# A transformer block in software pipeline: two fillings of the score banks for three, the block-diagonal copies on ScalarE, and new orders for every engine

## The chip, the cores and the metric

The kernel runs on one core of a Trainium2 chip. The metric is the device time of one execution in microseconds. The core has TensorE (matmuls; PE in the views, with PEld for its weight loads), VectorE (DVE), ScalarE (ACT), GpSimd (POOL) and SyncE (SP), which issues the DMAs. Each engine works through its own list of instructions in order, and the lists are tied together by semaphores alone.

## The reference, cut to what matters

x has 32 sequences of 256 tokens with 128 features. All is float32.

```
x = x + 0.5 * ffn(layernorm(x))                  # "ffn1"
x = x + block(layernorm(x))                      # attention and a gelu network
x = x + 0.5 * ffn(layernorm(x))                  # "ffn2", same weights

ffn(x)   = (silu(x Wg) * (x Wu)) Wd              # hidden 384, int weights / 127
block(x): h = layernorm(x) * w + b;  Q, K, V = h Wq, h Wk, h Wv    # 16 heads of 8
          Q, K rotated by position (cos, sin)
          P = softmax(Q K^T / sqrt(8) + mask)    # key s allowed where 0 <= t - s < 125
          x = x + (P V) Wo * ls1
          x + (gelu(layernorm2(x) W1 + b1) W2 + b2) * ls2          # hidden 512
```

## The kernel before, in words

**Tiling.** Work goes by pairs of sequences: 512 tokens, 16 pairs. Every pair goes through the same list of some 45 parts on TensorE (transposes of normalised inputs "lnT", the three gate and three up products of each ffn, the down products, four products for q, k and their rotated forms "qk", "v", scores, "pv", "wo", four "w1" groups and "w2"), and matching parts on the other engines.

**The orders.** Nothing is scheduled at run time. Five tuples (`PE_ORDER`, `VE_ORDER`, `SC_ORDER`, `POOL_ORDER`, `SP_ORDER`, lines 45 to 77) hold the parts of one pass of each engine. An entry `(lag, name, ...)` means: in pass k do this part for pair k - lag. `walk` (line 260) runs the passes, from 0 to 15 plus the largest lag of that engine. So a pass holds parts of several pairs at once: on TensorE lags 0 to 3, which makes 19 passes. Lags are relative to an engine's own pass count; pass k of VectorE is not at the same time as pass k of TensorE.

**Banks.** PSUM has eight banks. Four together are X (`bx`), for scores alone; one is O, for pv; three are D0, D1 and D2, for all else. `BANK` says which part uses which, and `before` (line 96) finds the part that used it last; a part on TensorE waits until that one's result has been read (`bank_free`, line 476).

**Scores.** Two halves (w = 0, 1: the two sequences of the pair), each cut into 8 blocks of 32 positions, with 4 groups of heads side by side in the four X banks, 512 columns each. They are computed twice. First "max": per block a mask and q k^T by `qblk` as weights; VectorE takes the row maxima ("mx", line 701). GpSimd turns these into small corrections ("nm"), TensorE transposes them ("nmT"), ScalarE copies them ("nmx"). Then "main": mask, correction and the transposed scores with `kblk` as weights; ScalarE takes the exponent ("exp", line 433). The blocks don't fit X at once: `MAX_UNITS` and `MAIN_UNITS` cut each half into three fillings of X, so X is filled and emptied 12 times per pass, one after the other: a filling waits for the reader of the one before.

**Copies.** `qblk` and `kblk` hold q and k with all but one of four head rows zeroed, so that 32 rows of weights give 128 rows of scores. Four instructions per half make them ("blkq", "blkk", line 689): a product of the 128 x 256 source with one column of `head_rows`, on VectorE.

**The SP queue.** Per pass: "vdma", 16 DMAs that spread the values into `vblk` (line 295, after ScalarE's "vx"), "load", the x of a later pair (line 283), "store", a result (line 300, after VectorE's "res" of ffn2). Each waits in the queue for the one before it. VectorE's "stat" of ffn1 (line 637) waits for the load, and stands in `VE_ORDER` right ahead of "x2" (line 681), which reads the bank of "w2".

Of the kernel before, what the change touches and what calls it, by code (L numbers as in the profile page):

```python
# [7 lines left out]
ACT = mybir.ActivationFunctionType  # L8
AX = mybir.AxisListType
# [6 lines left out]
B, T, D = 32, 256, 128  # L16
# [13 lines left out]
G, J, BLK = 4, 4, 32  # L30
NB = T // BLK
# [3 lines left out]
MAX_UNITS = ((0, 1, 2), (3, 4, 5), (6, 7))  # L35
MAX_FROM = (0, 0, 0, 0, 4, 36, 68, 100)
MAX_WIDE = (96, 96, 96, 156, 156, 156, 156, 156)
MAIN_UNITS = ((0, 1, 2), (3, 4), (5, 6, 7))
# [7 lines left out]
    (1, "qk", 1), (2, "main", 0, 1), (1, "qk", 2), (2, "nmT", 1), (0, "lnT", "ffn1"), (2, "main", 0, 2), (1, "qk", 3),  # L46
    (2, "main", 1, 0), (2, "pv", 0), (0, "gate", "ffn1", 0), (3, "lnT", "ffn2"), (2, "main", 1, 1), (0, "up", "ffn1", 0),
    (0, "gate", "ffn1", 1), (2, "main", 1, 2), (3, "gate", "ffn2", 0), (0, "gate", "ffn1", 2), (1, "max", 0, 0),
    (2, "pv", 1), (0, "up", "ffn1", 1), (3, "gate", "ffn2", 1), (3, "up", "ffn2", 0), (1, "max", 0, 1), (1, "v"),
    (0, "up", "ffn1", 2), (2, "wo"), (1, "max", 0, 2), (3, "gate", "ffn2", 2), (0, "down", "ffn1"), (3, "up", "ffn2", 1),  # L50
# [8 lines left out]
    (3, "blkk", 0), (3, "mx", 1, 2), (3, "blkk", 1), (0, "stat", "ffn1"), (4, "x2"), (2, "rot", 0), (2, "rot", 1),  # L59
    (4, "stat", "ffn2"), (2, "rot", 2), (2, "rot", 3), (2, "blkq", 0), (3, "norm", 0), (1, "sg", "ffn1", 0),  # L60
    (1, "mul", "ffn1", 0), (2, "blkq", 1), (2, "mx", 0, 0), (1, "sg", "ffn1", 1), (1, "sg", "ffn1", 2),
    (4, "sg", "ffn2", 0),
)
SC_ORDER = (
    (3, "lnx", "gelu"), (3, "lnh", "gelu"), (3, "gelu", 0), (3, "gelu", 1), (2, "nmx", 0), (1, "lnx", "attn"),
    (3, "gelu", 2), (3, "gelu", 3), (1, "lnh", "attn"), (2, "exp", 0, 0), (0, "lnx", "ffn1"), (2, "exp", 0, 1),
    (2, "nmx", 1), (2, "exp", 0, 2), (3, "lnx", "ffn2"), (0, "lnh", "ffn1"), (2, "exp", 1, 0), (0, "tanh", "ffn1", 0),
    (3, "lnh", "ffn2"), (2, "exp", 1, 1), (2, "exp", 1, 2), (3, "tanh", "ffn2", 0), (0, "tanh", "ffn1", 1),
    (0, "tanh", "ffn1", 2), (3, "tanh", "ffn2", 1), (1, "vx"), (3, "tanh", "ffn2", 2),
)  # L70
POOL_ORDER = (
    (2, "nm", 0), (0, "rs", "ffn1"), (3, "lo", "gelu"), (1, "rs", "attn"), (2, "nm", 1), (3, "ux"), (1, "lo", "attn"),
    (1, "add", 0), (3, "rs", "ffn2"), (2, "uu"), (0, "lo", "ffn1"), (3, "lo", "ffn2"), (1, "add", 1), (2, "rs", "gelu"),
)
SP_ORDER = (
    (3, "vdma"), (0, "load"), (4, "store"),
)
BANK = {
# [39 lines left out]
def build(nc, a):  # L118
    with ExitStack() as ctx:
# [9 lines left out]
        def count(name, per=1):  # L129
            return Count(ctx.enter_context(nc.semaphore(name)), per)  # L130
# [109 lines left out]
        max_full = count("max_full", 6)  # L240
        mx_done = count("mx_done", 6)
# [3 lines left out]
        main_full = count("main_full", 6)  # L245
        exp_done = count("exp_done", 6)
# [59 lines left out]
        def _(pool):  # L306
# [7 lines left out]
            def part(k, i, par, name, w=None):  # L314
                if name == "rs":
# [4 lines left out]
                    pool.wait_ge(xn_done[w].sem, xn_done[w].of(i - 2))  # L320
                    pool.tensor_tensor(minus_mean[w][:], mean, minus_one[:], ALU.mult)  # L321
# [43 lines left out]
                elif name == "nm":  # L365
                    n = 5 * w
                    pool.wait_ge(mx_done.sem, mx_done.of(i, 3 * w + 3))
                    pool.wait_ge(nmt_full.sem, nmt_full.of(i - 1, w + 1))
                    to = [nparts[w][:, :, :, J * c:J * c + J] for c in range(3)]
                    pool.tensor_tensor(e0[:], nm[w][:].unsqueeze(3).to_broadcast([P, NB, G, J]),  # L370
                                       minus_head.unsqueeze(1).unsqueeze(1).to_broadcast([P, NB, G, J]), ALU.mult)\
                        .then_inc(nm_done.sem, 1)
                    pool.wait_ge(nm_done.sem, nm_done.of(i, n + 1))
                    pool.tensor_copy(to[0], e0[:]).then_inc(nm_done.sem, 1)
                    pool.wait_ge(nm_done.sem, nm_done.of(i, n + 2))
                    pool.tensor_tensor(e1[:], e0[:], to[0], ALU.subtract).then_inc(nm_done.sem, 1)
# [8 lines left out]
        def _(sc):  # L385
            def part(k, i, par, name, w=None, c=None):
# [63 lines left out]
        def _(pe):  # L450
# [3 lines left out]
            def three_products(to, still, moving):  # L454
# [31 lines left out]
            def part(k, i, par, name, w=None, c=None):  # L486
# [117 lines left out]
        def _(ve):  # L604
# [26 lines left out]
            def part(k, i, par, name, w=None, c=None):  # L631
# [57 lines left out]
                elif name in ("blkq", "blkk"):  # L689
                    src, to, done = (qT, qblk, blkq_done) if name == "blkq" else (kT, kblk, blkk_done)  # L690
                    if name == "blkq":
                        ve.wait_ge(max_full.sem, max_full.of(i - 1, 3 * w + 3))
                        ve.wait_ge(r_done.sem, r_done.of(i, 1))
                    else:
                        ve.wait_ge(main_full.sem, main_full.of(i - 1, 3 * w + 3))
                        ve.wait_ge(r_done.sem, r_done.of(i, 2))
# [81 lines left out]
```

## Time and profile before

| | us |
|---|---|
| median of 3 runs | 960.46 (952.69 to 960.6) |
| the profiled execution | 959.92 |
| its span, first to last instruction | 958.1 |
| PE busy | 832.7 (87%) |
| DVE busy | 606.8 (63%) |
| ACT busy | 447.0 (47%) |
| POOL busy | 423.9 (44%) |

Matmuls overlap, so PE's busy time says that something is in the array and not that it runs at its peak; its mean granted clock was 0.934 of full speed. Shares of the span are averages over stretches with different limits, so what a pass costs is read from stretches of one pass.

### The profile page before, as it was taken

The numbers are of one execution on the slowest core, as the hardware profiler recorded it, in microseconds if no ns is written. First come the engines' busy times: TensorE is split into PE (matmuls) and PEld (weight loads), VectorE is DVE, ScalarE is ACT, GpSimd is POOL, SyncE is SP. The second block draws the span as 40 slices with busy tenths as digits, with TensorE's granted clock in tenths as the row PEclk, the third lists the DMA queues.
The fourth block names the chain that finished last, engine by engine and source line by source line (L and its number), as shares of the span: only waits on it lengthen the run. The fifth ranks groups of instructions, "written<-read, shape, count | busy, mean of one in ns | idle before, by whom it ended". The sixth has DMA issues, their size and how long they took to land.

```text
span 958.1 us, 30660 instructions
## 1 busy us (share of the span) xinstructions
PE 832.7 (87%) x12992; PEld 676.0 (71%) x12992; DVE 606.8 (63%) x1265; ACT 447.0 (47%) x720; POOL 423.9 (44%) x746
## 2 busy tenths in 40 slices
PE   2478899898998989899898989989898899998874
PEld 2356678686786868678686868768687777776753
DVE  5384758575674857567485755848575685957232
ACT  2215273636455363645536364453636447363431
POOL 5334463525454352546435254553526455362311
PEclk9788999999997999999798998999899999999887
DMA  3000100101000010100001010000101000000000
GB/s 132 11 17 9 24 2 2 35 3 35 3 20 17 2 35 2 35 3 21 16 2 35 3 35 3 19 19 2 34 2 35 3 18 8 16 11 18 9 12 11
DMA packets 55623, 17.20 MB, mean 18 GB/s; under 512 B 37696, under 2 KB 54848, under 8 KB 55488
## 3 DMA queue, kind: packets, MB, share of 16 engines
q1 hardware_dynamic: 55488, 15.25, 6.6%
q8 instruction: 104, 1.70, 0.7%
q14 instruction: 31, 0.25, 0.1%
HBM read 6.84 MB, written 4.19 MB: 12 GB/s over the span
## 4 chain that ended last, share of the span: by engine, by line
PE 60%; POOL 11%; issue 10%; DVE 7%; SPq 6%; ACT 4%; DMA 2%; POOLq 0%; ACTq 0%; DVEq 0%
PE bo L576 9%; PE D L506 9%; PE D L456 8%; PE D L458 6%; PE D L457 5%; SPq L295 5%; PE bx L564 5%; PE bx L536 5%; PE D L492 3%; DVE nm L707 3%; POOL u L356 3%; PE D L586 2%; PE bx L531 2%; PE bx L554 2%; PE D L521 2%
## 5 line engine op out<-in xcount | busy, mean ns | idle before, releaser
L707 DVE TENSOR_REDUCE nm<-bx 128x12 f32<-128x1152 f32 (+2 forms) x96 | 157.5, 1640 | 30.8 <-PE bx L536 30.5
L440 ACT ACTIVATE pT<-bx 128x1872 f32<-128x1872 f32 (+2 forms) x96 | 117.5, 1224 | 61.0 <-PE bx L564 60.7
L423 ACT ACTIVATE th<-D 128x512 f32<-128x512 f32 x96 | 54.5, 598 | 177.2 <-PE D L458 176.4
L321 POOL TENSOR_TENSOR minus_mean_gelu<-mv_gelu,minus_one 128x4 f32<-128x4 f32 x16 | 3.2, 201 | 228.1 <-DVE mv_gelu L645 228.1
L576 PE MATMUL bo<-pT,vblk 128*32 128x156 f32 (+4 forms) x2048 | 100.7, 275 | 0.0
L712 DVE RECIPROCAL rden<-bo 128x256 f32<-128x256 f32 x32 | 56.3, 1758 | 67.1 <-PE bo L576 67.1
L576 PE MATMUL bo<-pT,fconst 128*32 128x156 f32 (+4 forms) x2048 | 94.4, 268 | 0.0
L506 PE MATMUL D<-wdown,act 128*128 128x128 f32 x768 | 91.8, 276 | 1.9 <-DVE act L661 1.9
L506 PEld LDWEIGHTS D<-wdown,act 128*128 128x128 f32 x768 | 89.8, 193 | 4.1 <-DVE act L661 2.9
L564 PE MATMUL bx<-qT,kblk 32*128 32x156 f32 (+4 forms) x2048 | 92.6, 313 | 0.0
L536 PE MATMUL bx<-kT,qblk 32*128 32x156 f32 (+1 forms) x2048 | 79.9, 283 | 0.0
L564 PEld LDWEIGHTS bx<-qT,kblk 32*128 32x128 f32 x2048 | 79.5, 211 | 0.0
L661 DVE TENSOR_TENSOR act<-th,D 128x512 f32<-128x512 f32 x96 | 64.5, 684 | 20.6 <-PE D L458 20.0
L686 DVE TENSOR_TENSOR rot<-D,fconst 128x512 f32<-128x512 f32 x64 | 42.7, 681 | 53.7 <-PE D L458 53.7
L456 PE MATMUL D<-hT_attn,wqk 128*128 128x512 f32 x64 | 34.7, 542 | 47.2 <-DVE x L681 40.7
L637 DVE BATCH_NORM_STATS2 stats_ffn<-x_in 128x6 f32<-128x128 f32 x64 | 13.9, 280 | 95.9 <-DMA x_in<-in_x 95.9
L536 PEld LDWEIGHTS bx<-kT,qblk 32*128 32x128 f32 x2048 | 74.0, 187 | 0.0
L492 PE MATMUL D<-ident,xn 128*128 128x128 f32 x256 | 48.1, 319 | 29.8 <-ACT xn L396 29.6
L654 DVE SCALAR_TENSOR_TENSOR th<-th,D 128x512 f32<-128x512 f32 x96 | 61.5, 677 | 16.5 <-ACT th L423 16.3
L576 PEld LDWEIGHTS bo<-pT,vblk 128*32 128x32 f32 x2048 | 66.8, 138 | 6.6 <-issue 4.0
L346 POOL TENSOR_TENSOR hT_back<-full_back,hT_back 128x512 fp32r<-128x512 f32 x32 | 40.9, 1278 | 65.4 <-ACT hT_back L415 54.4
L364 POOL TENSOR_TENSOR qT<-rot 128x512 f32<-128x512 f32 x16 | 20.4, 1276 | 104.0 <-DVE rot L686 104.0
(131 smaller groups left out, 1921.1 us busy)
## 6 DMA issues: line engine op xcount, KB each, us to landing
x_in<-in_x SPq DMA_DIRECT2D x16, 256.0 KB, 3.0
vblk<-vn SPq DMA_DIRECT2D x256, 16.0 KB, 1.8
out_y<-x SPq DMA_DIRECT2D x16, 256.0 KB, 2.3
bconst<-in_bconst SPq DMA_DIRECT2D x1, 575.0 KB, 4.6
w<-in_w SPq DMA_DIRECT2D x2, 256.0 KB, 5.8
wqkv<-in_wqkv SPq DMA_DIRECT2D x1, 320.0 KB, 3.5
fconst<-in_fconst SPq DMA_DIRECT2D x1, 276.0 KB, 4.1
gate_i<-in_w_gate SPq DMA_DIRECT2D x1, 192.0 KB, 2.5
```

The source lines that it names most:

```text
L440: sc.activation(pT[w][:, :, at:at + wide], bxv[:, :, 0:wide], ACT.Exp, scale=HD ** -0.5).then_inc(exp_done.sem, 1)
L456: pe.matmul(to, still[0], moving[0], start=True, stop=False)
L458: return pe.matmul(to, still[0], moving[1], start=False, stop=True)
L492: mm = pe.transpose(to[:, t * P:(t + 1) * P], xn[SIDE[w]][:, t], ident[:])
L506: mm = pe.matmul(to[:, t * D:(t + 1) * D], act[SIDE[w]][:, n, t * P:(t + 1) * P], wdown[:, n], start=(n == 0), stop=(n == CH - 1))
L536: mm = pe.matmul(bxv[:, g, to:to + MAX_WIDE[b]], qblk[w][rows_of(g), b].rearrange("p j t -> p (j t)"), kT[par][rows_of(g), first:first + M ...
L564: mm = pe.matmul(bxv[:, g, to:to + n], kblk[w][rows_of(g), b].rearrange("p j t -> p (j t)"), qT[par][rows_of(g), w * T + b * BLK:w * T + b ...
L576: mm = pe.matmul(bo[rows_of(g), half * T + b * BLK:half * T + b * BLK + n], still, pT[w][:, g, at:at + n], start=(b == 0 and half == 0), s ...
L654: ve.scalar_tensor_tensor(t, t, 1.0, bd[BANK["gate", w, c]][:], ALU.add, ALU.mult).then_inc(sg_done[w].sem, 1)
L661: ve.tensor_tensor(act[SIDE[w]][:, c], th[SIDE[w]][:, (CH * par + c) % 2], bd[BANK["up", w, c]][:], ALU.mult)\
L707: ve.tensor_reduce(nm[w][:, blocks[0]:blocks[-1] + 1].rearrange("p b g -> p g b"), bxv[:, :, 0:wide].rearrange("p g (b c) -> p g b c", b=l ...
L712: ve.reciprocal(rden[:], bo[:, T:2 * T]).then_inc(rden_done.sem, 1)
```

## The change

Blocks are put into two fillings of X in place of three, with narrower max blocks (64, 64, 96, 128 for the first four, where it was 96, 96, 96, 156). The maxima of a filling whose blocks differ in width are taken by one reduction per run of equal widths: four in the first filling, one in the second. "blkq" and "blkk" go from VectorE to ScalarE, as an activation Copy with the column of `head_rows` as scale. All five orders and the banks are new. TensorE's lags go to 4 (20 passes), SP's queue is vdma, store, load. One wait is added ahead of "rs" on GpSimd, on that part's own count of the pair before.

```diff
-MAX_UNITS = ((0, 1, 2), (3, 4, 5), (6, 7))
+MAX_UNITS = ((0, 1, 2, 3, 4), (5, 6, 7))
+MAX_RUNS = (((0, 1), (2,), (3,), (4,)), ((5, 6, 7),))
 MAX_FROM = (0, 0, 0, 0, 4, 36, 68, 100)
-MAX_WIDE = (96, 96, 96, 156, 156, 156, 156, 156)
-MAIN_UNITS = ((0, 1, 2), (3, 4), (5, 6, 7))
+MAX_WIDE = (64, 64, 96, 128, 156, 156, 156, 156)
+MAIN_UNITS = ((0, 1, 2), (3, 4, 5, 6, 7))
...
 PE_ORDER = (
...
+    (3, "main", 0, 0), (4, "w1", 0), (4, "w1", 1), (4, "w1", 2), (4, "w1", 3), (2, "qk", 3), (1, "gate", "ffn1", 0),
+    (4, "w2"), (3, "nmT", 1), (3, "main", 0, 1), (1, "gate", "ffn1", 1), (1, "up", "ffn1", 0), (1, "gate", "ffn1", 2),
+    (3, "main", 1, 0), (3, "pv", 0), (3, "main", 1, 1), (1, "up", "ffn1", 1), (1, "up", "ffn1", 2), (4, "lnT", "ffn2"),
+    (2, "max", 0, 0), (1, "down", "ffn1"), (4, "gate", "ffn2", 0), (4, "gate", "ffn2", 1), (4, "up", "ffn2", 0),
+    (3, "pv", 1), (2, "v"), (2, "max", 0, 1), (4, "gate", "ffn2", 2), (3, "wo"), (1, "lnT", "attn"), (2, "max", 1, 0),
+    (4, "up", "ffn2", 1), (4, "up", "ffn2", 2), (1, "qk", 0), (0, "lnT", "ffn1"), (4, "down", "ffn2"), (2, "max", 1, 1),
+    (2, "nmT", 0), (3, "lnT", "gelu"), (1, "qk", 1), (1, "qk", 2),
 )
 VE_ORDER = (
...
+    (2, "sg", "ffn1", 1), (2, "sg", "ffn1", 2), (4, "norm", 0), (2, "mul", "ffn1", 1), (2, "mul", "ffn1", 2),
+    (3, "mx", 0, 0), (2, "res", "ffn1"), (2, "stat", "attn"), (5, "sg", "ffn2", 0), (5, "mul", "ffn2", 0),
+    (5, "sg", "ffn2", 1), (4, "norm", 1), (3, "mx", 0, 1), (5, "sg", "ffn2", 2), (4, "u2"), (4, "stat", "gelu"),
+    (5, "mul", "ffn2", 1), (5, "mul", "ffn2", 2), (3, "mx", 1, 0), (2, "rot", 0), (5, "res", "ffn2"), (3, "mx", 1, 1),
+    (2, "rot", 1), (2, "rot", 2), (2, "rot", 3), (0, "stat", "ffn1"), (1, "sg", "ffn1", 0), (4, "x2"), (4, "stat", "ffn2"),
+    (1, "mul", "ffn1", 0),
 )
 SC_ORDER = (
...
+    (3, "nmx", 1), (3, "exp", 0, 1), (1, "tanh", "ffn1", 1), (2, "blkq", 0), (3, "exp", 1, 0), (1, "tanh", "ffn1", 2),
+    (4, "lnx", "ffn2"), (3, "exp", 1, 1), (4, "lnh", "ffn2"), (2, "blkq", 1), (4, "tanh", "ffn2", 0), (2, "blkk", 0),
+    (4, "tanh", "ffn2", 1), (2, "blkk", 1), (2, "vx"), (1, "lnx", "attn"), (4, "tanh", "ffn2", 2), (1, "lnh", "attn"),
+    (0, "lnx", "ffn1"), (0, "lnh", "ffn1"), (3, "lnx", "gelu"), (2, "nmx", 0), (3, "lnh", "gelu"), (3, "gelu", 0),
+    (3, "gelu", 1), (3, "gelu", 2), (3, "gelu", 3), (2, "exp", 0, 0), (0, "tanh", "ffn1", 0),
 )
 POOL_ORDER = (
...
+    (5, "lo", "ffn2"), (2, "rs", "attn"), (2, "lo", "attn"), (4, "rs", "gelu"), (3, "nm", 0), (4, "lo", "gelu"),
+    (1, "lo", "ffn1"), (3, "nm", 1), (2, "add", 0), (4, "ux"), (4, "rs", "ffn2"), (2, "add", 1), (0, "rs", "ffn1"),
+    (2, "uu"),
 )
 SP_ORDER = (
-    (3, "vdma"), (0, "load"), (4, "store"),
+    (4, "vdma"), (6, "store"), (0, "load"),
 )
 BANK = {
...
+    ("main", 0, 0): "X", ("w1", 0): "D0", ("w1", 1): "D2", ("w1", 2): "D1", ("w1", 3): "D0", ("qk", 3): "D2",
+    ("gate", "ffn1", 0): "D1", ("w2",): "D0", ("nmT", 1): "D2", ("main", 0, 1): "X", ("gate", "ffn1", 1): "D0",
...
@@ def build, GpSimd, "rs"
+                    pool.wait_ge(rs.sem, rs.of(i - 1))
...
@@ def build, ScalarE
+                elif name in ("blkq", "blkk"):
+                    src, to, done = (qT, qblk, blkq_done) if name == "blkq" else (kT, kblk, blkk_done)
...
+                    for j in range(J):
+                        ins = sc.activation(to[w][:, :, j], src[par][:, w * T:(w + 1) * T].rearrange("p (b t) -> p b t", b=NB),
+                                            ACT.Copy, scale=head_rows[:, j:j + 1])
+                    ins.then_inc(done.sem, 1)
@@ def build, VectorE
-                    for j in range(J):
-                        ins = ve.tensor_scalar(to[w][:, :, j], src[par][:, w * T:(w + 1) * T].rearrange("p (b t) -> p b t", b=NB),
-                                               head_rows[:, j:j + 1], None, ALU.mult)
-                    ins.then_inc(done.sem, 1)
                 elif name == "mx":
...
-                    wide = sum(MAX_WIDE[b] for b in blocks)
-                    ve.tensor_reduce(nm[w][:, blocks[0]:blocks[-1] + 1].rearrange("p b g -> p g b"),
-                                     bxv[:, :, 0:wide].rearrange("p g (b c) -> p g b c", b=len(blocks)), AX.X, ALU.max)\
-                        .then_inc(mx_done.sem, 1)
+                    for run in MAX_RUNS[c]:
+                        at, wide = MAX_AT[run[0]] - MAX_AT[blocks[0]], MAX_WIDE[run[0]]
+                        ins = ve.tensor_reduce(nm[w][:, run[0]:run[-1] + 1].rearrange("p b g -> p g b"),
+                                               bxv[:, :, at:at + wide * len(run)].rearrange("p g (b c) -> p g b c", c=wide),
+                                               AX.X, ALU.max)
+                    ins.then_inc(mx_done.sem, 1)
```

The counts of `max_full`, `mx_done`, `main_full` and `exp_done` go from 6 to 4 per pair with it. The arithmetic of the rest is as it was.

## Rows read from the trace of the kernel before

**Rows 1.** Windows: from:to, length, busy us of PE, PEld, DVE, ACT, POOL; clock, DMA
```profile
157.95:213.57 55.62, 50.35 (x814) 41.26 (x814) 37.15 (x79) 27.77 (x45) 26.05 (x46) 0.97 0.07 17
...
436.08:493.13 57.05, 52.91 (x815) 43.00 (x814) 37.28 (x78) 27.88 (x45) 26.04 (x46) 0.91 0.07 16
773.96:824.32 50.36, 48.82 (x815) 40.21 (x814) 36.55 (x71) 27.72 (x45) 26.05 (x46) 1.00 0.06 13
824.32:875.32 51.00, 46.66 (x824) 38.16 (x823) 37.18 (x73) 26.16 (x41) 25.78 (x48) 1.00 0.06 13
875.32:958.10 82.78, 61.04 (x756) 48.39 (x756) 27.70 (x58) 30.45 (x45) 20.16 (x34) 0.84 0.06 14
```
**Rows 2.** TensorE's timeline at one wait: start, us, what, [idle before <-releaser]
```profile
461.81 0.79 PE L456 MATMUL D<-hT_attn,wqk 128*128 128x512 f32 x1 [3.67 <-DVE x L681]
```
**Rows 3.** Busy time by window, the stretch right after that wait
```profile
461.81:470.50 8.69, 8.69 (x102) 6.38 (x106) 4.83 (x16) 3.69 (x8) 7.31 (x13) 0.50 0.01 4
```
**Rows 4.** The chain of waits that ended at it: start, us, what
```profile
444.34 0.70 DVE x L671
...
456.57 2.93 DMA x_in<-in_x
```
**Rows 5.** The SP queue's timeline between: start, us, what
```profile
445.54 10.94 SPq L295 DMA_DIRECT2D vblk<-vn  x16
```
**Rows 6.** Who waited for whom: us in total, times, longest
```profile
DVE stats_ffn L637 <- DMA x_in<-in_x: 95.9, 13, 8.6
```
**Rows 7.** VectorE's groups by form: count, busy us, mean ns, idle before
```profile
L707 DVE TENSOR_REDUCE nm<-bx 128x12 f32<-128x1872 f32 x32 | 67.5, 2108 | 6.6 <-PE bx L536 6.6
L698 DVE TENSOR_SCALAR qblk<-qT,fconst 128x256 f32<-128x256 f32 x128 | 57.3, 507 | 0.0
L698 DVE TENSOR_SCALAR kblk<-kT,fconst 128x256 f32<-128x256 f32 x128 | 44.5, 409 | 0.0
L707 DVE TENSOR_REDUCE nm<-bx 128x12 f32<-128x1152 f32 x32 | 43.4, 1357 | 20.4 <-PE bx L536 20.2 <-POOL nparts L380 0.2
```
**Rows 8.** ScalarE's groups by form and one of GpSimd, the same columns
```profile
L440 ACT ACTIVATE pT<-bx 128x1872 f32<-128x1872 f32 x32 | 55.4, 1732 | 5.4 <-PE bx L564 5.2
L423 ACT ACTIVATE th<-D 128x512 f32<-128x512 f32 x96 | 54.5, 598 | 177.2 <-PE D L458 176.4
L440 ACT ACTIVATE pT<-bx 128x768 f32<-128x768 f32 x32 | 26.0, 813 | 49.9 <-PE bx L564 49.9
L346 POOL TENSOR_TENSOR hT_attn<-full_attn,hT_attn 128x512 fp32r<-128x512 f32 x16 | 20.3, 1268 | 11.2 <-ACT hT_attn L418 11.2
L418 ACT ACTIVATE full_back<-D,cols 128x512 f32<-128x512 f32 x16 | 12.4, 777 | 24.6 <-PE D L492 24.6
L432 ACT ACTIVATE nmT<-D 128x256 bf16<-128x256 f32 x32 | 12.3, 384 | 55.4 <-PE D L544 55.4
```
**Rows 9.** ScalarE's timeline: start, us, what, [idle before <-releaser]
```profile
446.38 1.28 ACT L445 ACT_TABLE_LOAD   x1 [3.19 <-PE D L458]
447.67 1.27 ACT L445 ACTIVATE act<-D,cols 128x512 f32<-128x512 f32 x2
...
449.10 1.65 ACT L396 ACTIVATE xn<-x,shift_attn,lnr 128x128 f32<-128x128 f32 x4
```
**Rows 10.** The chain of waits where TensorE runs without a wait
```profile
481.51 3.43 PE bo L576 x128
...
487.23 0.31 PE bx L531 x4
487.54 0.80 PE bx L536 x24
...
496.50 0.23 PE D L456
...
497.20 0.23 PE bx L531 x4
497.44 0.64 PE bx L536 x24
```

More of the change, by code:

```diff
@@ L45 @@
 PE_ORDER = (
[L46 to L50, printed above, removed]
@@ L51 @@
-    (3, "up", "ffn2", 2), (1, "max", 1, 0), (2, "lnT", "gelu"), (3, "down", "ffn2"), (1, "max", 1, 1), (2, "w1", 0),
-    (1, "nmT", 0), (2, "w1", 1), (1, "max", 1, 2), (2, "w1", 2), (2, "w1", 3), (1, "main", 0, 0), (0, "lnT", "attn"),
-    (2, "w2"), (0, "qk", 0),
[4 rows of a table added]
+    (3, "pv", 1), (2, "v"), (2, "max", 0, 1), (4, "gate", "ffn2", 2), (3, "wo"), (1, "lnT", "attn"), (2, "max", 1, 0),
+    (4, "up", "ffn2", 1), (4, "up", "ffn2", 2), (1, "qk", 0), (0, "lnT", "ffn1"), (4, "down", "ffn2"), (2, "max", 1, 1),
@@ L54 @@
+    (2, "nmT", 0), (3, "lnT", "gelu"), (1, "qk", 1), (1, "qk", 2),
 )
 VE_ORDER = (
[3 rows of a table removed]
[L59 to L62, printed above, removed]
[6 rows of a table added]
 )
 SC_ORDER = (
-    (3, "lnx", "gelu"), (3, "lnh", "gelu"), (3, "gelu", 0), (3, "gelu", 1), (2, "nmx", 0), (1, "lnx", "attn"),
@@ L66 @@
[L66 to L69, printed above, removed]
+    (3, "nmx", 1), (3, "exp", 0, 1), (1, "tanh", "ffn1", 1), (2, "blkq", 0), (3, "exp", 1, 0), (1, "tanh", "ffn1", 2),
@@ L70 @@
+    (4, "lnx", "ffn2"), (3, "exp", 1, 1), (4, "lnh", "ffn2"), (2, "blkq", 1), (4, "tanh", "ffn2", 0), (2, "blkk", 0),
+    (4, "tanh", "ffn2", 1), (2, "blkk", 1), (2, "vx"), (1, "lnx", "attn"), (4, "tanh", "ffn2", 2), (1, "lnh", "attn"),
+    (0, "lnx", "ffn1"), (0, "lnh", "ffn1"), (3, "lnx", "gelu"), (2, "nmx", 0), (3, "lnh", "gelu"), (3, "gelu", 0),
+    (3, "gelu", 1), (3, "gelu", 2), (3, "gelu", 3), (2, "exp", 0, 0), (0, "tanh", "ffn1", 0),
 )
 POOL_ORDER = (
-    (2, "nm", 0), (0, "rs", "ffn1"), (3, "lo", "gelu"), (1, "rs", "attn"), (2, "nm", 1), (3, "ux"), (1, "lo", "attn"),
@@ L73 @@
-    (1, "add", 0), (3, "rs", "ffn2"), (2, "uu"), (0, "lo", "ffn1"), (3, "lo", "ffn2"), (1, "add", 1), (2, "rs", "gelu"),
+    (5, "lo", "ffn2"), (2, "rs", "attn"), (2, "lo", "attn"), (4, "rs", "gelu"), (3, "nm", 0), (4, "lo", "gelu"),
+    (1, "lo", "ffn1"), (3, "nm", 1), (2, "add", 0), (4, "ux"), (4, "rs", "ffn2"), (2, "add", 1), (0, "rs", "ffn1"),
+    (2, "uu"),
 )
 SP_ORDER = (
-    (3, "vdma"), (0, "load"), (4, "store"),
+    (4, "vdma"), (6, "store"), (0, "load"),
 )
 BANK = {
[9 rows of a table removed]
[8 rows of a table added]
 }
@@ L239, in build @@
         vblk_done = count("vblk_done", 16 * 16)
-        max_full = count("max_full", 6)
-        mx_done = count("mx_done", 6)
+        max_full = count("max_full", 4)
+        mx_done = count("mx_done", 4)
         nm_done = count("nm_done", 2 * 5)
@@ L244, in build @@
         nmt_done = count("nmt_done", 2)
-        main_full = count("main_full", 6)
-        exp_done = count("exp_done", 6)
+        main_full = count("main_full", 4)
+        exp_done = count("exp_done", 4)
         pv_done = count("pv_done", 2)
@@ L366, in part @@
                     n = 5 * w
-                    pool.wait_ge(mx_done.sem, mx_done.of(i, 3 * w + 3))
+                    pool.wait_ge(mx_done.sem, mx_done.of(i, 2 * w + 2))
                     pool.wait_ge(nmt_full.sem, nmt_full.of(i - 1, w + 1))
@@ L429, in part @@
                 elif name == "nmx":
-                    sc.wait_ge(main_full.sem, main_full.of(i - 1, 3 * w + 3))
+                    sc.wait_ge(main_full.sem, main_full.of(i - 1, 2 * w + 2))
                     sc.wait_ge(nmt_full.sem, nmt_full.of(i, w + 1))
@@ L438, in part @@
                     sc.wait_ge(pv_done.sem, pv_done.of(i - 1, w + 1))
-                    sc.wait_ge(main_full.sem, main_full.of(i, 3 * w + c + 1))
+                    sc.wait_ge(main_full.sem, main_full.of(i, 2 * w + c + 1))
                     sc.activation(pT[w][:, :, at:at + wide], bxv[:, :, 0:wide], ACT.Exp, scale=HD ** -0.5).then_inc(exp_done.sem, 1)
+                elif name in ("blkq", "blkk"):
+                    src, to, done = (qT, qblk, blkq_done) if name == "blkq" else (kT, kblk, blkk_done)
+                    if name == "blkq":
+                        sc.wait_ge(max_full.sem, max_full.of(i - 1, 2 * w + 2))
+                        sc.wait_ge(r_done.sem, r_done.of(i, 1))
+                    else:
+                        sc.wait_ge(main_full.sem, main_full.of(i - 1, 2 * w + 2))
+                        sc.wait_ge(r_done.sem, r_done.of(i, 2))
+                    for j in range(J):
+                        ins = sc.activation(to[w][:, :, j], src[par][:, w * T:(w + 1) * T].rearrange("p (b t) -> p b t", b=NB),
+                                            ACT.Copy, scale=head_rows[:, j:j + 1])
+                    ins.then_inc(done.sem, 1)
                 elif name == "gelu":
@@ L466, in _ @@
                 "v": lambda i: (vn_done.sem, vn_done.of(i)),
-                "max": lambda i, s, n: (mx_done.sem, mx_done.of(i, 3 * s + n + 1)),
+                "max": lambda i, s, n: (mx_done.sem, mx_done.of(i, 2 * s + n + 1)),
                 "nmT": lambda i, s: (nmt_done.sem, nmt_done.of(i, s + 1)),
-                "main": lambda i, s, n: (exp_done.sem, exp_done.of(i, 3 * s + n + 1)),
+                "main": lambda i, s, n: (exp_done.sem, exp_done.of(i, 2 * s + n + 1)),
                 "pv": lambda i, s: (ot_done.sem, ot_done.of(i, s + 1)),
@@ L569, in part @@
                     pe.wait_ge(vblk_done.sem, vblk_done.of(i))
-                    pe.wait_ge(exp_done.sem, exp_done.of(i, 3 * w + 3))
+                    pe.wait_ge(exp_done.sem, exp_done.of(i, 2 * w + 2))
                     for b in range(NB):
@@ L688, in part @@
                                      (cosT, sinT)[w % 2].unsqueeze(1).to_broadcast([P, 2, T]), ALU.mult).then_inc(rot_done.sem, 1)
[L689 to L696, printed above, removed]
-                    for j in range(J):
-                        ins = ve.tensor_scalar(to[w][:, :, j], src[par][:, w * T:(w + 1) * T].rearrange("p (b t) -> p b t", b=NB),
-                                               head_rows[:, j:j + 1], None, ALU.mult)
-                    ins.then_inc(done.sem, 1)
                 elif name == "mx":
@@ L704, in part @@
                         ve.wait_ge(nm_done.sem, nm_done.of(i - 1, 5 * w + 1))
-                    ve.wait_ge(max_full.sem, max_full.of(i, 3 * w + c + 1))
-                    wide = sum(MAX_WIDE[b] for b in blocks)
-                    ve.tensor_reduce(nm[w][:, blocks[0]:blocks[-1] + 1].rearrange("p b g -> p g b"),
-                                     bxv[:, :, 0:wide].rearrange("p g (b c) -> p g b c", b=len(blocks)), AX.X, ALU.max)\
-                        .then_inc(mx_done.sem, 1)
+                    ve.wait_ge(max_full.sem, max_full.of(i, 2 * w + c + 1))
+                    for run in MAX_RUNS[c]:
[4 more added lines that the diff above has]
+                    ins.then_inc(mx_done.sem, 1)
                 elif name == "norm":
```

18 rows, old and new, of tables (BANK, VE_ORDER) are left out of this document.

## The prediction

> **What bounds the kernel now.** I first looked at the share of each engine on the page: TensorE is busy for 87% of the span, and nothing else is near. That is an average, so I then cut the span at the starts of the first network's down products, one cut per pass [rows 1]. From 157.95 to 773.96 us there are 11 passes, 56.0 us each; two stand there, the kind of 55.6 us and the kind of 57.05 us. The twelfth, from 773.96 to 824.32, does the same work (815 matmuls) in 50.36 us. What the reader should see: in that pass PE is busy for 48.82 us at a clock of 1.00, and idle for 1.54. In the pass of 57.05 it is idle for 4.1 us, and its 52.91 busy us are the same work at a clock of 0.91. In the pass of 55.62 it is idle for 5.3 us.
>
> So each usual pass loses about 5.6 us to something that the last one doesn't have. The timeline of TensorE names it: it waits 3.67 us for x2 on VectorE [rows 2]. The 8.69 us after this wait run at a clock of 0.50, the lower of the two levels, 1.2 GHz in place of 2.4 [rows 3]; at full clock this work would take half, so the wait is paid for twice, 3.7 us and about 4.3 us. (Not each pass pays the second part in full: 0.97 against 0.91.)
>
> The chain of waits says why x2 is late [rows 4]. VectorE ends the second network's residual ("res") at 445.04; its store goes out on the SP queue; behind it come the 16 small DMAs of vdma, which hold the queue for 10.94 us [rows 5]; only then, at 456.57, the load of x is issued, and lands 2.93 us later; the statistics wait for it, and x2 stands behind the statistics in VectorE's order. The table of waits has 13 such waits of VectorE for x, 95.9 us together [rows 6]. In the pass of 50.36 us there was no further pair to load. The bound is therefore TensorE's work, 48.8 us a pass, plus a queue that makes x2 late.
>
> **The change, part by part.** I walked the new orders by hand, with the durations of these rows, over one pass of TensorE from "main 0 0" (t = 0).
>
> *The SP queue.* Removed: the load behind vdma and ahead of x2. The new load of pair k waits for the first network's residual of pair k-2, which comes at t = 29 of a pass; it lands at 32 and is read by the statistics at t = 8 of the next pass, so some 26 us of slack. Behind it in the queue is vdma: "v" ends at t = 34.5, the copy at 35.5, the 16 issues at 46.5, and their first reader, pv 0, is at t = 16 of the next pass (some 19 us of slack). The store after that is ready at about 46.5 as well. The queue holds about 12 us of issues per pass. All of this is hidden by TensorE's pass; without that cover a late load costs what it costs now.
>
> *Two fillings for three.* On TensorE: per half, 4 mask matmuls fewer for max and 4 for main, 92 columns less, and one switch less each. A filling of three blocks is 1.11 us (mask 0.31, scores 0.80) with 156 columns per block and 0.87 (0.23 and 0.64) with 96 [rows 10]: a mask costs 0.1 us plus its columns, and scores of 24 instructions hardly fall with the width. Written out with such prices, the whole list comes to 48.1 us before and 47.5 after. So 0.6 us a pass less: 48.8 goes to 48.2.
> On VectorE: a reduction costs 0.16 us plus 1.043 ns per element [rows 7], from those of 1872 and 1152; new ones have 512, 384, 512 and 624 elements beside the old 1872, in sum 4.9 us per half, as before. On ScalarE: from 1872 and 768 elements [rows 8] an activation costs 0.17 us plus 0.83 ns per element, so one start less per half saves 0.35 us a pass. Neither is on the path.
>
> *Copies on ScalarE.* VectorE loses 57.3 + 44.5 us, 6.4 us a pass [rows 7], of 37.2 [rows 1]. It isn't the bound, so this is worth nothing by itself. ScalarE gets 16 activations a pass of 128 x 256 from SBUF with a scale by partition, a form that isn't in the trace. Low end: 0.38 us, the same size without such a scale (the copy for nmT [rows 8]). High end: 0.78 us, twice the columns with scale and bias by partition (into full_back [rows 8]). I take 0.52: four of 128 columns with both operands take 1.65 us, so 0.41 each back to back [rows 9], and 128 more columns are 0.11. That makes 8.3 us a pass, and ScalarE 27.8 - 0.35 + 8.3 = 36 us of 50. The bound from below excludes a gain here; a loss can come by order.
>
> The Trainium skill has a rule on just these copies ("VectorE: DVE Perf Modes", section "The TRN2 errata — SBUF-src ops pay a fixed extra latency per instruction"): for SBUF to SBUF it charges ScalarE 224 cycles plus the columns, VectorE 58. By it a copy would be an estimated 0.40 us on ScalarE, against 0.19 on VectorE in its two-fold mode, so the move would double the price of each; ScalarE would get 6.4 us a pass. The rows of VectorE say 0.41 to 0.51 [rows 7], so the trace doesn't agree on how cheap they were there, and with either price ScalarE stays below TensorE.
>
> *What stands behind the copies.* blkq 0 is ahead of exp 1 0. After exp 0 1 ScalarE has a tanh (0.60 [rows 8]), blkq 0 (2.1) and exp 1 0 (1.73 [rows 8]), done after 4.4 us; TensorE covers this with main 1 0 and pv 0 (3.43 us [rows 10]), 5.0 us, and only then main 1 1 needs X. At 0.64 us per copy the cover is gone, and at 0.78 main 1 1 waits 0.5 us and max 0 0 about as long. blkk 0 and 1 stand ahead of vx and the normalisation of attn, which have 0.5 us left.
>
> *New waits, by the walk.* (a) w1 0: after the transpose for gelu come two activations of ScalarE (1.5 us, starts 0.7 apart) and GpSimd's 1.27 [rows 8]; TensorE covers with two qk groups (0.70 each by [rows 10], 496.50 to 497.20) and main 0 0 (1.4): it waits about 0.2. (b) w1 3 uses the bank of w1 0, so it waits for gelu 0, which begins with a table load of 1.28 us after the wait [rows 9] and then 0.65; only two groups (1.4 us) cover it: about 0.9 with the hand-overs. (c) main 0 0 waits for the last reduction, 2.11 us [rows 7], under 2.3 us of cover; max 0 0 waits for exp 1 1 behind a normalisation of 1.65 us [rows 9]; 0.3 each way at most. Sum 1.4 to 1.7. The wait added on GpSimd is on a count reached a pass before: nothing.
>
> *The sum.* New pass: 48.2 + 1.7 = 49.9 us. Saved: 11 x (56.0 - 49.9) + (50.36 - 49.9) = 67.6 us. The passes ahead (157.95 us) and behind (51.00 + 82.78) I take as unchanged: one more pass with the same work, and each pair's way through it bound by waits as now; the ends for this are -12 and +12 us. The profiled execution took 959.9 (958.1 is its span), 0.5 below the median of the runs. 959.9 - 67.6 = **892 us**.
>
> **Rivals.** *A, half of it eaten.* The hand-overs cost more than the walk shows, since each of ScalarE's parts now has something queued ahead: a copy at 0.78, exp 1 0, max 0 0 and w1 3 late together, and some of the clock. A pass of 53.3: 11 x 2.7 less 2.9, so 960 - 27 = 933. For: ScalarE has less air. Against: the pass of 50.36 us runs with the same kind of hand-overs at 1.54 us idle.
>
> *B, slower.* One wait of the old size comes back, in the gelu chain: lnT gelu, two activations, GpSimd, w1 0, table load, gelu 0, w1 3. If it grows to the 3.67 us of [rows 2] and each pass then pays the low clock in full (4.3 us), a pass is 48.2 + 3.67 + 1.0 + 4.3 = 57.2, and the time 959.9 + 11 x 1.2 + 6.8 = 980. It decides where that wait passes 2.0 us (48.2 + 1.0 + 2.0 + 4.3 = 55.5, the mean of the twelve passes now); by 1% at 2.8. For: this chain is the longest one with little cover. Against: I get 0.9, and in [rows 1] waits of 1.54 us in all left the clock at 1.00. The Trainium skill bears on B ("TensorE: Matmul & The Clock Gate", section "A second HAM failure mode: psum-queue depth-cycling"): short idle times between groups of matmuls, made by cycling through banks, can let the clock fall over and over. By that rule B would need no long wait; the row at 1.00 speaks against it.
>
> *C, no change.* x2 stays late for a reason that the walk doesn't see (the load isn't issued when I think): passes of 55.5 to 56, 960 to 966.
>
> **How the numbers follow.** Chances: the forecast 0.70, A 0.18, C 0.05, B 0.07. The forecast's own range: a pass of 48.8 and -12 us at the ends give 867, 51.0 and +8 give 913. The range goes down to 866 and, to take in most of A, up to 930. A measurement of this kernel can tell about 1% from no change. Faster by over 1%: 0.70 + 0.18 = 0.88; within 1%: 0.05; slower: 0.07.
>
> **What would show it.** Right: no wait of VectorE's ffn1 statistics for x; no wait for x2 ahead of qk; passes of about 50 us with a clock near 1.00; 16 copies a pass on ScalarE at about 0.52 us; TensorE's longest regular wait at w1 3, about 0.9 us. Wrong: a wait over 2 us in each pass, a clock below 0.95 in mid span, ScalarE's copies at 0.8 us or more, or partial passes at the ends that are longer by over 12 us.

## The result and the profile after

The changed kernel took 870.9 us (median of 4, 870.3 to 872.26), the kernel before 957.61 in the same comparison: ratio 0.910, 95% interval 0.905 to 0.915. The prediction was 892 (866 to 930). The profiled execution took 872.26 us with a span of 870.4.

First the windows, columns as in [rows 1]. The first two are one pass each, cut at the first network's down products. The last three lie in the run-out and are cut at the second network's down products, since the first network's have ended:

```profile
138.07:186.15 48.08, 47.03 (x800) 40.50 (x796) 31.41 (x66) 33.82 (x61) 25.62 (x47) 1.00 0.09 19
...
667.03:715.09 48.06, 47.02 (x800) 40.50 (x796) 30.24 (x58) 33.80 (x61) 24.05 (x43) 1.00 0.06 13
...
732.21:780.31 48.10, 41.78 (x744) 34.84 (x744) 24.33 (x44) 26.99 (x44) 18.16 (x32) 0.93 0.07 13
780.31:828.39 48.08, 35.41 (x611) 29.10 (x611) 17.01 (x34) 20.14 (x27) 10.49 (x22) 0.89 0.05 10
828.39:870.40 42.01, 24.41 (x118) 19.77 (x118) 7.35 (x17) 11.50 (x20) 5.85 (x9) 0.75 0.04 13
```

All twelve full passes are alike, with or without a further load: 48.06 us, PE busy for 47.02, clock 1.00. Before, they were 56.0 (eleven) and 50.36. The last three windows are the run-out: two more passes of 48.1 us, though TensorE has less and less to do, and a rest of 42.0.

The starts of that down product of pair 3 and pair 15, after (L518) and before (L506), cut the span in three:

```profile
138.07 2.94 PE L518 MATMUL D<-wdown,act 128*128 128x128 f32 x24
...
715.09 2.94 PE L518 MATMUL D<-wdown,act 128*128 128x128 f32 x24
```
```profile
157.79 2.84 PE L506 MATMUL D<-wdown,act 128*128 128x128 f32 x24
...
824.15 2.84 PE L506 MATMUL D<-wdown,act 128*128 128x128 f32 x24
```

The twelve passes between went from 666.4 to 577.0 us, 89.3 less. The run-in is 19.7 us shorter, the run-out 21.4 longer (155.3 against 133.9): they cancel.

TensorE's timeline has two regular waits left, at the first and the fourth group of w1 (its start, length, what, idle before and releaser):

```profile
451.42 0.47 PE L468 MATMUL D<-hT_back,w 128*128 128x512 f32 x1 [0.18 <-POOL hT_back L346]
...
454.46 0.50 PE L468 MATMUL D<-hT_back,w 128*128 128x512 f32 x1 [0.71 <-ACT act L457]
```

The SP queue in one pass: the load goes out alone, 6.5 us ahead of the 16 issues; the store comes last.

```profile
430.20 0.37 SPq L282 DMA_DIRECT2D x_in<-in_x  x1
436.76 11.28 SPq L294 DMA_DIRECT2D vblk<-vn  x16
448.15 0.52 SPq L299 DMA_DIRECT2D out_y<-x  x1
```

The statistics that read this load, on VectorE:

```profile
456.84 0.86 DVE L649 BATCH_NORM_STATS2 stats_ffn<-x_in 128x6 f32<-128x128 f32 x4
```

And the groups by form that answer to [rows 6 to 8] (count, busy us, mean ns, idle before): VectorE's statistics have one wait for x, of 3.1 us, in place of 13; the copies are on ScalarE.

```profile
L708 DVE TENSOR_REDUCE nm<-bx 128x12 f32<-128x1872 f32 x32 | 67.4, 2105 | 7.9 <-PE bx L548 7.9
...
L708 DVE TENSOR_REDUCE nm<-bx 128x8 f32<-128x512 f32 x32 | 22.1, 690 | 30.3 <-PE bx L548 30.3
...
L649 DVE BATCH_NORM_STATS2 stats_ffn<-x_in 128x6 f32<-128x128 f32 x64 | 13.8, 278 | 3.1 <-DMA x_in<-in_x 3.1
```
```profile
L450 ACT ACTIVATE qblk<-qT,fconst 128x256 f32<-128x256 f32 x128 | 54.3, 502 | 0.0
L450 ACT ACTIVATE kblk<-kT,fconst 128x256 f32<-128x256 f32 x128 | 54.0, 497 | 0.0
```

### The profile page after: what moved, and what is told of

Read it like the earlier page. It is cut to its first block, busy times and chain, and to the rows that moved or that the text cites. A ratio compares the mean times of both kernels' runs of the same rounds, so it can differ in the third digit from the quotient of the medians.

```text
span 870.4 us, 30085 instructions
## 1 busy us (share of the span) xinstructions
PE 778.0 (89%) x12736; PEld 662.2 (76%) x12736; DVE 511.8 (59%) x1073; ACT 543.3 (62%) x944; POOL 417.0 (48%) x746
## 4 chain that ended last, share of the span: by engine, by line
PE 46%; issue 22%; POOL 20%; DVE 7%; ACT 5%; POOLq 0%; DMA 0%; DVEq 0%; SPq 0%; ACTq 0%
PE D L609 7%; PE bo L588 6%; PE D L468 6%; PE D L518 6%; PE bx L576 5%; PE D L470 4%; PE D L469 4%; POOL hT_back L346 3%; PE bx L548 2%; POOL hT_attn L346 2%; ACT L457 2%; POOL rstd_u L331 2%; POOL rstd_attn L339 2%; POOL rstd_gelu L325 2%; ACT act L457 2%
## 5 line engine op out<-in xcount | busy, mean ns | idle before, releaser
L708 DVE TENSOR_REDUCE nm<-bx 128x8 f32<-128x512 f32 (+4 forms) x160 | 146.2, 964 | 38.2 <-PE bx L548 38.2
L440 ACT ACTIVATE pT<-bx 128x1872 f32<-128x1872 f32 x64 | 111.7, 1745 | 53.0 <-PE bx L576 52.8
L518 PE MATMUL D<-wdown,act 128*128 128x128 f32 x768 | 94.6, 281 | 5.6 <-DVE act L673 5.6
L518 PEld LDWEIGHTS D<-wdown,act 128*128 128x128 f32 x768 | 89.8, 195 | 10.1 <-DVE act L673 5.8
L576 PE MATMUL bx<-qT,kblk 32*128 32x156 f32 (+4 forms) x2048 | 75.8, 286 | 0.0
L548 PE MATMUL bx<-kT,qblk 32*128 32x156 f32 (+3 forms) x2048 | 74.8, 284 | 0.0
L504 PE MATMUL D<-ident,xn 128*128 128x128 f32 x256 | 41.6, 288 | 35.2 <-ACT xn L396 35.2
L576 PEld LDWEIGHTS bx<-qT,kblk 32*128 32x128 f32 x2048 | 67.3, 188 | 0.0
L609 PEld LDWEIGHTS D<-w,act 128*128 128x128 f32 x512 | 59.4, 192 | 4.6 <-ACT act L457 3.4
L504 PEld LDWEIGHTS D<-ident,xn 128*128 128x128 f32 x256 | 31.6, 148 | 40.2 <-issue 36.3
L609 PE MATMUL D<-w,act 128*128 128x128 f32 x512 | 60.0, 275 | 1.9 <-ACT act L457 1.9
L588 PEld LDWEIGHTS bo<-pT,fconst 128*32 128x32 f32 x2048 | 59.9, 113 | 1.1
```

The source lines that it names most:

```text
L504: mm = pe.transpose(to[:, t * P:(t + 1) * P], xn[SIDE[w]][:, t], ident[:])
L518: mm = pe.matmul(to[:, t * D:(t + 1) * D], act[SIDE[w]][:, n, t * P:(t + 1) * P], wdown[:, n], start=(n == 0), stop=(n == CH - 1))
L548: mm = pe.matmul(bxv[:, g, to:to + MAX_WIDE[b]], qblk[w][rows_of(g), b].rearrange("p j t -> p (j t)"), kT[par][rows_of(g), first:first + M ...
L576: mm = pe.matmul(bxv[:, g, to:to + n], kblk[w][rows_of(g), b].rearrange("p j t -> p (j t)"), qT[par][rows_of(g), w * T + b * BLK:w * T + b ...
L588: mm = pe.matmul(bo[rows_of(g), half * T + b * BLK:half * T + b * BLK + n], still, pT[w][:, g, at:at + n], start=(b == 0 and half == 0), s ...
L609: mm = pe.matmul(to[:, t * D:(t + 1) * D], act[BACK][:, n, t * P:(t + 1) * P], w2[:, n], start=(n == 0), stop=(n == CF - 1))
```

## The experiments

**The load alone.** The kernel before with one line changed:

```diff
-    (3, "vdma"), (0, "load"), (4, "store"),
+    (0, "load"), (3, "vdma"), (4, "store"),
```

> The kernel before with one edit: in SP's order the load of x stands ahead of vdma and the store. Theory (the load behind 16 issues makes x2 late, and that is what a usual pass loses): the wait of VectorE's ffn1 statistics for x and TensorE's 3.7 us wait for x2 go, all passes become like the one of 50.4 us at clock 1.00, and the time is 957.6 - 11 x 5.6 = 896 us (888 to 904). Rival (x2 is late for another reason, or the next chain in line takes its place): passes of 54 to 56 us, 940 to 958 us.

Measured: 896.15 us, ratio 0.936 (0.934 to 0.938). Its windows (columns as above):

```profile
411.65:461.95 50.30, 48.78 (x813) 40.19 (x812) 37.68 (x79) 27.69 (x45) 26.00 (x46) 1.00 0.08 18
461.95:512.37 50.42, 48.78 (x813) 40.20 (x812) 37.48 (x79) 27.69 (x45) 26.09 (x46) 1.00 0.08 18
```

Passes of 50.4, clock 1.00, and no wait for x2 is left in the table of waits. So, in the old order, the place of the load in SP's queue cost 61 us, the half-speed stretches included. The changed kernel saves 87 in all.

**Two fillings in the old order.** The former, with the third entries struck and the units of the change; copies on VectorE (the wait added on GpSimd is in it too):

```diff
-MAX_WIDE = (96, 96, 96, 156, 156, 156, 156, 156)
+MAX_WIDE = (64, 64, 96, 128, 156, 156, 156, 156)
...
-    ... (2, "main", 0, 2), ... (2, "main", 1, 2), ... (1, "max", 0, 2), ... (1, "max", 1, 2), ...
```

> The former with two fillings per half in place of three (the blocks, widths and reductions of the changed kernel), the third entries struck from the old orders; the copies stay on VectorE. Theory by the prices of the prediction: TensorE's busy time per pass falls by 0.6 us from 48.8, 10 us of time less than the former, if the larger fillings bring no new waits. Rival (the fillings are worth what the changed kernel's busy time shows, 48.8 - 47.0 = 1.8 us): busy 47.0 per pass, about 28 us less than the former.

Measured: 936.91 us, ratio 0.979 (0.977 to 0.981), 41 us slower than the load alone. Both theories were wrong on the time: the first had set new waits aside with an "if", the second had none, and they came. A window, and TensorE's four long waits, as they recur in each pass:

```profile
431.10:483.98 52.88, 48.40 (x797) 39.76 (x796) 36.11 (x83) 27.67 (x43) 26.04 (x46) 1.00 0.08 17
```
```profile
410.56 0.47 PE L458 MATMUL D<-hT_ffn,wgate 128*128 128x512 f32 x1 [1.04 <-POOL hT_ffn L348]
...
423.00 0.50 PE L458 MATMUL D<-hT_ffn,wup 128*128 128x512 f32 x1 [1.03 <-DVE th L656]
...
430.31 0.50 PE L458 MATMUL D<-hT_back,wgate 128*128 128x512 f32 x1 [0.85 <-DVE u L677]
...
444.20 0.50 PE L458 MATMUL D<-hT_back,w 128*128 128x512 f32 x1 [1.12 <-ACT act L447]
```

Busy time falls by 0.4 us, near my 0.6 and far from 1.8. Idle time goes from 1.5 to 4.5. The first of the four waits stood in the load alone too (0.94 us in the pass from 411.65); the other three are new and make up the difference. Two of them stand where a filling was struck: the gate group behind wo (0.85), and w1 2 (1.12). So fewer fillings are worth little as work, and cost time unless the order is made anew. Also to be seen: 4.5 us idle in pieces of up to 1.1 leave the clock at 1.00, where 4.1 with one piece of 3.67 left it at 0.91 [rows 1 to 3].

**The copies back on VectorE**, in the changed kernel, placed where it idles:

```diff
-    (2, "sg", "ffn1", 1), (2, "sg", "ffn1", 2),
+    (2, "sg", "ffn1", 1), (3, "blkq", 0), (3, "blkk", 0), (2, "sg", "ffn1", 2),
...
+    ... (2, "stat", "attn"), (3, "blkq", 1), ... (2, "rot", 2), (3, "blkk", 1), ...
```

Their four entries are struck from ScalarE's order.

> The changed kernel with blkq and blkk back on VectorE, put into its order where it idles; all else as changed. Theory (the move of the copies is off the path, since neither VectorE nor ScalarE bounds a pass): 871 us within 1% (862 to 880), passes of 48.1 us. Rival (the free room on VectorE is what keeps TensorE fed): waits of TensorE for VectorE, passes of 50 us or more, 900 us.

Measured: 876.27 us (874.86 to 877.26), ratio 0.915 (0.914 to 0.917). Passes are the same, and so is the run-out; the run-in is not:

```profile
479.53:527.58 48.05, 47.01 (x800) 40.50 (x797) 37.56 (x82) 27.79 (x43) 26.28 (x47) 1.00 0.08 19
```
```profile
142.97 2.94 PE L505 MATMUL D<-wdown,act 128*128 128x128 f32 x24
...
719.78 2.94 PE L505 MATMUL D<-wdown,act 128*128 128x128 f32 x24
```

Pair 3 is at 142.97 in place of 138.07: the move of the copies gives 5 us, all in the run-in (in this placement of mine), and nothing per pass. What it shortens there stays open.

**The load a pass later**, in the changed kernel:

```diff
-    (4, "vdma"), (6, "store"), (0, "load"),
+    (4, "vdma"), (6, "store"), (1, "load"),
```

> The changed kernel with the load given one pass later in SP's order, so that it again stands behind the 16 issues of vdma and the store. By the walk the load of a pair then lands about 6 us ahead of its statistics, in place of 26. Theory (the load has slack): 871 us within 1%. Rival (the slack is less than the walk says): VectorE's ffn1 statistics wait for x, passes over 49 us, 885 us or more.

Measured: 870.63 us (869.81 to 871.47), passes of 48.05. The SP queue, and the statistics of the same pair:

```profile
448.85 0.43 SPq L282 DMA_DIRECT2D x_in<-in_x  x1
```
```profile
456.77 0.86 DVE L649 BATCH_NORM_STATS2 stats_ffn<-x_in 128x6 f32<-128x128 f32 x4
```

With 2.9 us to land it is there 5.0 us ahead of them. The load stands behind vdma again and costs nothing: it is the lead over the reader that matters, not the place as such.

**Less work for TensorE**, in the changed kernel:

```diff
-                pe.matmul(to, still[1], moving[0], start=False, stop=False)
```

> The changed kernel with two products in place of three in each of the 20 groups of gate, up, qk and w1 (the product of the weight's remainder is left out): 20 x 0.23 = 4.6 us less for TensorE per pass, nothing else touched. Theory (a pass is bound by TensorE's work plus its two waits of 0.9 us): passes of 43.5 to 45 us, about 805 to 830 us. Rival (a chain through the other engines of about 48 us closes each pass as well; the passes at the end, with 41.8 and 35.4 us of PE busy, took 48.1 all the same): passes of 47 to 48 us, 860 to 871.

Measured: 844.74 us, ratio 0.882 (0.879 to 0.885), between the two. Windows of one full pass and of two passes of the run-out, and the longer waits in a full one:

```profile
413.31:459.68 46.37, 43.28 (x780) 36.42 (x777) 30.97 (x66) 33.67 (x60) 25.56 (x47) 1.00 0.09 20
...
708.19:753.33 45.14, 37.45 (x730) 31.73 (x731) 24.04 (x44) 26.96 (x44) 18.00 (x32) 0.96 0.07 14
753.33:801.04 47.71, 33.66 (x600) 27.48 (x601) 17.01 (x34) 20.12 (x27) 10.70 (x22) 0.89 0.05 10
```
```profile
435.80 0.38 PE L565 MATMUL bx<-bconst 32*128 32x468 bf16 x4 [0.53 <-DVE nm L707]
...
440.23 0.51 PE L468 MATMUL D<-hT_back,w 128*128 128x512 f32 x1 [1.20 <-ACT act L457]
...
449.70 0.38 PE L565 MATMUL bx<-bconst 32*128 32x468 bf16 x4 [0.38 <-ACT pT L440]
...
458.20 0.39 PE L542 MATMUL bx<-bconst 32*128 32x508 bf16 x4 [0.40 <-ACT pT L440]
```

Of the 4.6 us that I reckoned, TensorE's busy time falls by 3.7 (47.02 to 43.28), and 1.7 come out per pass. The other 2.0 turn into waits, for the score banks and at w1 3 (idle 1.04 to 3.09). So the changed kernel's pass is bound by TensorE, with the hand-overs only about 1.7 us behind.

**More cover for the gelu chain**, in the changed kernel:

```diff
-    (3, "main", 0, 0), (4, "w1", 0), (4, "w1", 1), ...
+    (4, "w1", 0), (3, "main", 0, 0), (4, "w1", 1), ...
-    ... (2, "max", 1, 1), (2, "nmT", 0), (3, "lnT", "gelu"), (1, "qk", 1), ...
+    ... (2, "nmT", 0), (3, "lnT", "gelu"), (2, "max", 1, 1), (1, "qk", 1), ...
```

> The changed kernel with nmT 0 and the transpose for gelu ahead of the last filling for max, and main 0 0 behind w1 0, so that more work covers the gelu chain. Theory (TensorE's waits at w1 0 and w1 3, 0.18 + 0.71 us a pass, are the chain's alone): the second goes, the first becomes about 0.5; 0.35 us a pass less, 865 us. Rival (the wait only moves, to main 0 0 behind the last reduction or to w2): 868 to 876.

Measured: 867.56 us (865.63 to 869.04). Since this was not beside the changed kernel on one chip, both were run again together:

> The changed kernel as it is, beside the next run on the same chip: 870 to 872 us, passes of 48.1 us.

> The kernel with nmT 0 and the transpose for gelu ahead of the last filling for max, and main 0 0 behind w1 0, again, to be set against the changed kernel on one chip. If its passes of 47.6 us, 0.47 less than the changed kernel's, are what makes the time: 0.993 to 0.996 of the changed kernel, 864 to 868 us. If its gain was the chip's: the same time.

Measured: 870.18 (869.42 to 870.45) and 867.18 (866.48 to 868.28): 3.0 us or 0.34% less, and no run of the one reaches the other; the expected ratio was 0.993 to 0.996, so it gives a little less than its passes promised. A pass of it, and the one wait that its timeline shows in a pass, at w1 0:

```profile
378.62:426.20 47.58, 47.13 (x801) 40.54 (x797) 31.38 (x66) 34.11 (x61) 25.60 (x47) 1.00 0.09 19
```
```profile
450.39 0.47 PE L468 MATMUL D<-hT_back,w 128*128 128x512 f32 x1 [0.38 <-POOL hT_back L346]
```

Pair 3 to pair 15 takes 571.7 us (140.71 to 712.41) where the changed kernel's second profile has 576.95 (137.18 to 714.13). So the passes give 5.2 us in these two profiles, 0.44 each, but the run-in is 3.5 us longer and the run-out 0.5, which leaves 1.2 between the profiled spans (866.5 and 867.7). Why the run-in is longer stays open. Among the kernels that leave out no product this is the fastest found.

**Each copy twice** on ScalarE, in the changed kernel, the second into a spare tile:

```diff
+                        sc.activation(spare[name, w][:, :, j], src[par][:, w * T:(w + 1) * T].rearrange("p (b t) -> p b t", b=NB),
+                                      ACT.Copy, scale=head_rows[:, j:j + 1])
```

> The changed kernel with each of ScalarE's 16 copies per pass made once more, into a tile that nobody reads: +7.2 us of ScalarE per pass by 0.45 each, 41 of 48 us. Theory (the copies are covered up to about 0.64 us each; beyond it exp 1 0 and what stands behind it come late): exp 1 0 is done 1.3 us or more after its cover ends, blkk holds vx and the normalisation of attn, and passes take 50.5 to 53 us, 900 to 935 us. Rival (the cover is larger than the walk says): under 880 us.

Measured: 891.69 us, ratio 0.930 (0.927 to 0.933): between the two. Its pass, and ScalarE's timeline at blkq 0 with the exponent behind it:

```profile
413.10:462.50 49.40, 47.24 (x797) 40.53 (x797) 31.27 (x66) 40.03 (x75) 25.64 (x47) 1.00 0.08 19
```
```profile
426.25 0.51 ACT L452 ACTIVATE spare_blkq<-qT,fconst 128x256 f32<-128x256 f32 x1
426.65 0.50 ACT L454 ACTIVATE qblk<-qT,fconst 128x256 f32<-128x256 f32 x1
...
429.44 1.71 ACT L442 ACTIVATE pT<-bx 128x1872 f32<-128x1872 f32 x1
```

A copy lasts 0.50 us by its record, but the next starts 0.40 later, so 16 more cost 6.2 us of busy ScalarE. That makes passes 1.34 us longer, with new waits of TensorE: 0.55 us for the normalisation of attn, 0.30 ahead of v (released by VectorE) and 0.17 at a filling. I had exp 1 0 late by 1.3 us; the 0.17 stands in its place, so the cover was about 1 us larger than I had walked.

## Why the prediction was right, and where a size was off

**The bound and the queue: right.** The pass of 50.36 us did show what is left when x2 isn't held up; moving the load alone gave it in every pass. In the changed kernel the load is issued at 430.20 and its statistics run at 456.84, so with the 2.9 us that it takes to land it is 23.7 us early; I had 26.

**The waits of the new order: right in place and size.** w1 0 waits 0.18 (0.2 predicted), w1 3 0.71 (0.9), and exp 1 0 and main 0 0 don't stand out. TensorE is idle for 1.04 us a pass where I had 1.7; most of the 0.6 that I had set aside as "at most" didn't come.

**The copies: right that they are off the path, too dear in the sum.** I took 0.52 us each for the engine's time and got 0.40, so 6.4 us a pass in place of 8.3. By the records, in which VectorE's copies were 6.4 us a pass, ScalarE's are 6.8 (54.3 + 54.0 us in 16 pairs). I had added 0.11 for 128 more columns to the 0.41 of an activation with scale and bias by partition (start to start it is (1.65 - 0.48) / 3 = 0.39); the copies, with twice the columns but the scale alone, take as long. The rule of the Trainium skill ("VectorE: DVE Perf Modes", section "The TRN2 errata — SBUF-src ops pay a fixed extra latency per instruction") gives an estimated 0.40 for them, which agrees with the start to start here, not with the record of 0.50. Its doubling by the move doesn't show, since VectorE's copies were dearer than by the rule.

**The pass: the mis-sized term.** I had 49.9 us and it is 48.06; over twelve passes that is 22 us, and about the whole difference of 892 to 871. Of the 1.84 us, 0.66 are the waits above and 1.18 are work. The step that failed is "48.8 goes to 48.2": it takes TensorE's work outside the fillings as the same in the new order, and it isn't.

Each matmul counted from its start to the next one's start (or to its end, where TensorE then idles), the score matmuls take 11.97 us a pass in the load alone, 11.25 with two fillings in the old order and 11.39 in the changed kernel. So the 0.6 for the fillings was the right size. But the 60 wide products of gate, up, qk and w1 (512 columns) take 16.38, 16.41 and 15.27 us. The old order with two fillings and the changed one issue the same number of TensorE instructions (12736 each in the whole run) at clock 1.00, and are busy for 48.4 and 47.0 us: 1.14 of the 1.4 us are in these 60, 0.36 in the transposes and 0.27 in wo, and the rest is 0.4 the other way. The waits don't make it: in the old order the 60 take the same with 1.5 us of idle time and with 4.5. What differs is what stands beside them. From the kernel with two fillings in the old order, the start of one row of wide products, and the end of another with the score bank's mask behind it:

```profile
466.43 0.50 PE L458 MATMUL D<-hT_ffn,wup 128*128 128x512 f32 x1
466.76 0.39 PE L459 MATMUL D<-hT_ffn,wup 128*128 128x512 f32 x1
467.00 0.39 PE L460 MATMUL D<-hT_ffn,wup 128*128 128x512 f32 x1
...
469.53 0.40 PE L460 MATMUL D<-hT_ffn,wgate 128*128 128x512 f32 x1
469.86 0.39 PE L533 MATMUL bx<-bconst 32*128 32x508 bf16 x4
```

Start to start, the first of a row takes 0.33 us, one between two of its kind 0.23, and the last ahead of a filling of the score banks 0.33 again. A row starts, behind another part or a wait, 13 times a pass in the old order and 8 times in the new one, and ends at such a filling 6 times in the old and once in the new (and once at pv, with 0.33 too). So the new order gains by putting wide products side by side, and my sum had no term for it. The sum of my list, 47.5, which I set aside for the busy time of the 50.36 us pass, was nearer.

**What the parts are worth.** The load's place: 61 us, in the old order. Two fillings in the old order: 41 us lost. The copies: 5 us, at the start, in the new order. From the load alone to the changed kernel it is 25 us; what isn't the copies is the new order and its fillings together, with waits of 1.04 us. Fillings and order weren't tried apart in the new one.

**The ends: right only in the sum, by luck.** I took them as unchanged within 12 us; they are 19.7 shorter and 21.4 longer, and ends longer by over 12 us were one of my signs of being wrong. With one lag more, the first passes hold less and the last ones too, which fits but wasn't tried apart. A pass of the run-out still takes 48.1 us with TensorE busy for 41.8 or 35.4 (46.4 and 48.0 in the second profile of the same kernel), so TensorE doesn't bound it. The way of one pair through all engines does, as I read it: with less work for TensorE the second of these passes took 47.71 in place of 48.08. The clock is at 0.93 and 0.89 there.

**The rivals.** A named ScalarE's queue, and time does go there, but only with copies twice as many, and then 1.34 us a pass, more of it ahead of attn's normalisation and v than at the score banks that A named. B's chain is the one with the wait, at 0.71 us. The rule of the Trainium skill that I put beside B ("TensorE: Matmul & The Clock Gate", section "A second HAM failure mode: psum-queue depth-cycling") doesn't show in the full passes here: with two fillings in the old order, four waits of about 1 us a pass left the clock at 1.00. C is out: the load was it.

## What to carry to other kernels

Look for the one pass that lacks a part of the work: it shows what the others would be without it, and here gave 896 us, which the load alone then took. A small DMA that is due early should not stand in a queue behind many issues that wait for late work; if it must, give it a pass of lead. When parts are merged, see what they had covered. Take an engine's work from start-to-start times, and see what stands beside each part: like products side by side took less here than the same products apart.

## What was not expected of the hardware

The clock stayed at full speed with 4.5 us of idle time per pass in pieces of up to 1.1 us, and fell to half after one of 3.67. That gives no limit between the two: in the run-out of the changed kernel it fell after a piece of 1.95 us, with shorter ones before it, and 3.4 us at 0.50 followed. TensorE's timeline and the window:

```profile
752.60 0.38 PE L566 MATMUL bx<-bconst 32*128 32x468 bf16 x4 [1.95 <-ACT pT L440]
```
```profile
753.46:756.87 3.41, 3.41 (x60) 2.50 (x56) 0.00 (x0) 2.98 (x5) 3.41 (x7) 0.50 0.02 5
```

An activation's record (0.50 us) is longer than what it takes from the engine (0.40) by about 0.1 us. A product of 512 columns takes 0.23 us between two of its kind, and 0.33 as the first of a row or ahead of the score products.
